# Folding x, divided by the attention gate, into the sums of pair 1 instead of the last pair

## The diff under test

The inverse of the clamped attention gate is made once by VectorE, written to DRAM with the two gates, and read back broadcast to all partitions. In pair 1 (taken out of the loop on GpSimd and VectorE) GpSimd multiplies x by it and adds the product to `acc`, for each of the four sequences. In the last pair `add_gated` is gone; VectorE adds the last output to `acc` and multiplies the sum by the gate. GpSimd's splits of the last FFN weights come earlier in its order. The first FFN group waits for all but one of the remainders (`chunk_lo`) before its gate half and for the last one before its up half. Two more products of zeros stand between the first two transposes of rows.

```diff
-WARM, WARM_ROWS = 13, 3
+WARM, WARM_MID, WARM_ROWS = 13, 2, 3
...
+            sp.wait_ge(ga_inverted, 1)
+            sp.dma_start(gates_dram[2], ga_inverse[:, :]).then_inc(gates_out, 16)
...
-            sp.wait_ge(gates_out, 32)
+            sp.wait_ge(gates_out, 48)
+            sp.dma_start(ga_inverse_bc.rearrange("p b d -> p (b d)"),
+                         gates_dram[2].rearrange("b d -> (b d)").partition_broadcast(P)).then_inc(inverse_in, 16)
...
-            def add_gated(b):
-                pool.wait_ge(outp_added, B * (PAIRS - 2) + b + 1)
-                tiles = slice(2 * b, 2 * b + 2)
-                g = gates_bc[:, 0, b:b + 1, :].broadcast_to([P, 2, D])
-                link(pool.tensor_tensor(acc[:, tiles, :], acc[:, tiles, :], g, ALU.mult))
-                pool.tensor_tensor(x_sb[:, tiles, :], x_sb[:, tiles, :], acc[:, tiles, :], ALU.add)\
-                    .then_inc(xg_ready, 1)
+            def divide_x(b):
+                tiles = slice(2 * b, 2 * b + 2)
+                pool.tensor_tensor(x_sb[:, tiles, :], x_sb[:, tiles, :],
+                                   ga_inverse_bc[:, b:b + 1, :].broadcast_to([P, 2, D]), ALU.mult).then_inc(x_divided, 1)
+            def fold_x(b):
+                tiles = slice(2 * b, 2 * b + 2)
+                pool.wait_ge(x_divided, b + 1)
+                pool.wait_ge(outp_added, b + 1)
+                pool.tensor_tensor(acc[:, tiles, :], acc[:, tiles, :], x_sb[:, tiles, :], ALU.add).then_inc(x_folded, 1)
...
+                    if folding and i == 1:
+                        pool.wait_ge(inverse_in, 16)
+                        divide_x(0)
+                    if folding and i in (2, 4, 6):
+                        fold_x(i // 2 - 1)
+                    if folding and i in (3, 5, 7):
+                        divide_x(i // 2)
+                    if folding and i == 7:
+                        fold_x(3)
...
             def last_pair_of_heads():
-                pool.wait_ge(gates_in, 16)
                 normalise(n0, 0)
-                add_gated(0)
                 normalise(n0 + 1, 1)
                 pool.wait_ge(wffn_in, 16 * PAIRS)
                 split_ffn(pair, 0, base + 1)
                 normalise(n0 + 2, 2)
-                add_gated(1)
+                split_ffn(pair, 1, base + 2)
                 pool.wait_ge(wo_in, 16 * PAIRS)
                 pool.wait_ge(outp_ready, B * pair)
-                split_o(pair, base + 2)
+                split_o(pair, base + 3)
                 normalise(n0 + 3, 3)
-                add_gated(2)
-                add_gated(3)
                 normalise(n0 + 4, 4)
-                split_ffn(pair, 1, base + 3)
+                split_ffn(pair, 2, base + 4)
                 ln2_root(0)
                 normalise(n0 + 5, 5)
                 normalise(n0 + 6, 6)
                 ln2_root(1)
                 normalise(n0 + 7, 7)
-                split_ffn(pair, 2, base + 4)
...
             pair_of_heads(0, True)
-            with pool.Fori(1, PAIRS - 1) as pair:
+            pair_of_heads(1, False, True)
+            with pool.Fori(2, PAIRS - 1) as pair:
                 pair_of_heads(pair, False)
...
             transpose_rows(0, 0)
+            keep_warm(WARM_MID)
             transpose_rows(0, 1)
             keep_warm(WARM_ROWS)
...
                 if g == 0:
                     pe.wait_ge(wffn_split, 2 * KT * F * FFN_PARTS // FFN_STEP)
-                    pe.wait_ge(chunk_lo, 2 * CHUNKS * PAIRS)
+                    pe.wait_ge(chunk_lo, 2 * CHUNKS * PAIRS - 1)
...
                 for kind in range(2):
+                    if g == 0 and kind == 1:
+                        pe.wait_ge(chunk_lo, 2 * CHUNKS * PAIRS)
...
-                dve.wait_ge(xg_ready, b + 1)
                 dve.wait_ge(gates_in, 16)
                 dve.tensor_tensor(acc[:, tiles, :], out_bank[:, :].rearrange("p (t d) -> p t d", t=2),
-                                  gates_bc[:, 0, b:b + 1, :].broadcast_to([P, 2, D]), ALU.mult).then_inc(outp_added, 1)
+                                  acc[:, tiles, :], ALU.add).then_inc(outp_added, 1)
                 dve.wait_ge(outp_added, u + 1)
-                link(dve.tensor_tensor(x_sb[:, tiles, :], x_sb[:, tiles, :], acc[:, tiles, :], ALU.add))
+                link(dve.tensor_tensor(x_sb[:, tiles, :], acc[:, tiles, :],
+                                       gates_bc[:, 0, b:b + 1, :].broadcast_to([P, 2, D]), ALU.mult))
...
+                    if first_pair and i == 4:
+                        dve.wait_ge(gates_row, 1)
+                        dve.reciprocal(ga_inverse[:, :], mod_rows[:, 0, 0, :]).then_inc(ga_inverted, 1)
```

More of the change, by code:

```diff
@@ L89, in adaln_block_kernel @@
         gate_tmp = sb("gate_tmp", [B, 2, D])
+        ga_inverse = sb("ga_inverse", [B, D])
         gates_bc = sb("gates_bc", [P, 2, B, D])
@@ L118, in adaln_block_kernel @@
         acc = sb("acc", [P, NT, D])
+        ga_inverse_bc = wmod_sb[:, 0, :, :].rearrange("p k n -> p (k n)").rearrange("p (b d) -> p b d", b=B)
         tanh_g, gated = wmod_sb[:, 0, :, :], wmod_sb[:, 1, :, :]
@@ L150, in adaln_block_kernel @@
                      (bank[7], 0), (bank[7], D), (bank[5], 0), (bank[6], 0)]
-        gates_dram = nc.dram_tensor("gates_scratch", [2, B, D], F32).ap()
+        gates_dram = nc.dram_tensor("gates_scratch", [3, B, D], F32).ap()
         x_in = [sem(f"x_in{i}") for i in range(3)]
@@ L161, in adaln_block_kernel @@
         mod_psum, mod_copied = sem("mod_psum"), sem("mod_copied")
-        gates_row = sem("gates_row")
+        gates_row, ga_inverted = sem("gates_row"), sem("ga_inverted")
+        inverse_in = sem("inverse_in")
         gates_out, gates_in = sem("gates_out"), sem("gates_in")
@@ L166, in adaln_block_kernel @@
         chain_p = sem("chain_p")
-        xg_ready = sem("xg_ready")
+        x_divided, x_folded = sem("x_divided"), sem("x_folded")
         var_ready, guess_ready = sem("var_ready"), sem("guess_ready")
@@ L260, in _ @@
             sp.wait_ge(gates_row, 2)
+            sp.wait_ge(ga_inverted, 1)
+            sp.dma_start(gates_dram[2], ga_inverse[:, :]).then_inc(gates_out, 16)
             for g in range(2):
                 sp.dma_start(gates_dram[g], mod_rows[:, g, g, :]).then_inc(gates_out, 16)
-            sp.wait_ge(gates_out, 32)
+            sp.wait_ge(gates_out, 48)
+            sp.dma_start(ga_inverse_bc.rearrange("p b d -> p (b d)"),
+                         gates_dram[2].rearrange("b d -> (b d)").partition_broadcast(P)).then_inc(inverse_in, 16)
             sp.dma_start(gates_bc[:, :, :, :].rearrange("p g b d -> p (g b d)"),
-                         gates_dram.rearrange("g b d -> (g b d)").partition_broadcast(P)).then_inc(gates_in, 16)
+                         gates_dram[0:2].rearrange("g b d -> (g b d)").partition_broadcast(P)).then_inc(gates_in, 16)
             with sp.Fori(2, PAIRS) as pair:
@@ L403, in ln2_root, with pair_of_heads @@
                 pool.tensor_tensor(shift, minus_mean, y, ALU.mult).then_inc(root_ready, 1)
-            def pair_of_heads(pair, first_pair):
+            def pair_of_heads(pair, first_pair, folding=False):
                 base = pair * per_pair
@@ L1170, in _, with pair_of_heads @@
             dve.wait_ge(mask_in, 16)
-            def pair_of_heads(pair, first_pair):
+            def pair_of_heads(pair, first_pair, folded=()):
                 for i in range(UNITS):
@@ L1192, in pair_of_heads @@
                         copy_modT(1, bank[7])
+                    if first_pair and i == 4:
+                        dve.wait_ge(gates_row, 1)
+                        dve.reciprocal(ga_inverse[:, :], mod_rows[:, 0, 0, :]).then_inc(ga_inverted, 1)
                     if first_pair and i == 7:
                         dve.wait_ge(acc_zero, 1)
+                    if folded and i in (0, 2, 4, 6):
+                        if folded[i // 2]:
+                            dve.wait_ge(x_folded, folded[i // 2])
                     if first_pair and i in (4, 6):
@@ L1225, in _ @@
             pair_of_heads(0, True)
-            with dve.Fori(1, PAIRS - 1) as pair:
-                pair_of_heads(pair, False)
+            pair_of_heads(1, False, (0, 0, 1, 2))
+            with dve.Fori(2, PAIRS - 1) as pair:
+                pair_of_heads(pair, False, (3, 4, 0, 0))
             last_pair_of_heads()
```

## What the kernel has to compute

```python
sa, ca, ga, sb, cb, gb = split6(silu(c) @ wmod)          # per sequence, 256 wide
ga = (2 * (ga >= 0) - 1) * maximum(abs(ga), 0.25)
gb = (2 * (gb >= 0) - 1) * maximum(abs(gb), 0.25)
h = layernorm(x) * (1 + ca) + sa
x = x + ga * (softmax(mask(q @ k.T * 128 ** -0.5)) @ v @ Wo)   # q, k, v = h @ Wq, h @ Wk, h @ Wv
h = layernorm(x) * (1 + cb) + sb
x = x + gb * ((silu(h @ w_gate.T) * (h @ w_up.T)) @ w_down.T)
```

## Baseline

| what | value |
|---|---|
| median of 3 runs | 393.02 us |
| the profiled execution's own time | 392.68 us |
| its span | 390.9 us |
| TensorE busy | 380.9 us (97%) |
| VectorE busy | 247.7 us (63%) |
| ScalarE busy | 204.8 us (52%) |
| GpSimd busy | 198.5 us (51%) |
| TensorE busy from 300 to 310 us | 7.07 of 10 us |
| TensorE busy from 310 to 320 us | 9.20 of 10 us |
| GpSimd busy from 290 to 300 us | 9.76 of 10 us |
| granted TensorE clock, 8 to 10 us, 10 to 11, 11 to 13, 13 to 14, 14 to 15 us | 1.00, 0.62, 0.50, 0.67, 1.00 |

### Its profile

The page is one execution under the profiler, slowest core; times in us unless marked ns, Lnnn a source line. Parts: engine busy times, 40 slices in busy tenths (PEclk is TensorE's granted clock), DMA queues, the critical chain, the costliest instruction groups (busy, mean ns, idle before and its releaser), DMA issues.

```text
span 390.9 us, 8423 instructions
## 1 busy us (share of the span) xinstructions
PE 380.9 (97%) x2744; PEld 353.0 (90%) x2744; DVE 247.7 (63%) x750; ACT 204.8 (52%) x548; POOL 198.5 (51%) x314
## 2 busy tenths in 40 slices
PE   8999999999999999999999999999998799999996
PEld 6869999989999999999999999999997799999886
DVE  5756666666666666666666666666768867362623
ACT  2556555555555555655555555555555735542420
POOL 2437874554366346435653554366479647422430
PEclk9899999999999999999999999999999999999999
DMA  6800106011210300030103001200100000000001
GB/s 235 293 1 1 29 3 223 8 29 30 92 27 0 112 9 27 0 121 0 27 0 121 0 27 21 99 27 0 40 2 1 2 3 0 2 29 0 28 2 54
DMA packets 7091, 16.80 MB, mean 43 GB/s; under 512 B 792, under 2 KB 1952, under 8 KB 6944
## 3 DMA queue, kind: packets, MB, share of 16 engines
q1 hardware_dynamic: 7072, 16.56, 12.8%
HBM read 15.50 MB, written 1.06 MB: 42 GB/s over the span
## 4 chain that ended last, share of the span: by engine, by line
PE 87%; POOL 6%; DVE 3%; ACT 2%; issue 2%; POOLq 0%; DVEq 0%; ACTq 0%
PE bank L203 25%; PE bank L204 25%; PE bank L205 25%; PE bank L531 2%; PE bank L597 2%; PE bank L600 2%; PE bank L598 2%; POOL acc L387 1%; POOL qkT_lo L484 1%; POOL x_all L388 1%; PE bank L599 1%; PE bank L640 1%; PE bank L515 1%; DVE wmod_sb L1251 1%; PE bank L539 1%
## 5 line engine op out<-in xcount | busy, mean ns | idle before, releaser
L902 ACT ACTIVATE prob<-prob,nmax 128x176 f32<-128x176 f32 (+1 forms) x128 | 59.9, 469 | 83.1 <-DVE nmax L1108 83.1
L311 POOL TENSOR_TENSOR prob<-prob,rinv 128x176 f32<-128x176 f32 x64 | 30.7, 480 | 117.2 <-DVE rinv L1116 117.2
L1122 DVE TENSOR_TENSOR pT_lo<-bank,pT_hi 128x432 fp32r<-128x432 f32 x64 | 38.9, 607 | 29.0 <-ACT pT_hi L908 28.8
L203 PE MATMUL bank<-hT_hi,wqk_hi 128*128 128x512 f32 x124 | 51.7, 417 | 0.0
L1096 DVE TENSOR_TENSOR qkT_lo<-bank,qkT_hi 128x512 fp32r<-128x512 f32 x64 | 43.7, 684 | 9.4 <-ACT qkT_hi L895 9.4
L205 PE MATMUL bank<-hT_hi,wqk_lo 128*128 128x512 f32 x124 | 48.6, 392 | 0.0
L204 PE MATMUL bank<-hT_lo,wqk_hi 128*128 128x512 f32 x124 | 48.5, 391 | 0.0
L908 ACT ACTIVATE pT_hi<-bank 128x432 fp32r<-128x432 f32 x64 | 33.9, 530 | 22.9 <-PE bank L600 22.9
L895 ACT ACTIVATE qkT_hi<-bank 128x512 fp32r<-128x512 f32 x64 | 38.0, 596 | 11.1 <-PE bank L205 8.3
L1108 DVE CUSTOM_DVE_ANT_0 prob<-bank,mask_sb 128x176 f32<-128x176 f32 (+1 forms) x128 | 43.6, 378 | 0.3
L1116 DVE RECIPROCAL rinv<-rsum 128x2 f32<-128x2 f32 x64 | 10.6, 166 | 45.3 <-ACT prob L902 45.2
(11 more groups left out here) (143 smaller groups left out, 1191.6 us busy)
## 6 DMA issues: line engine op xcount, KB each, us to landing
wqk_raw<-in_wattn SPq DMA_DIRECT2D x7, 512.0 KB, 4.2
wffn_raw<-in_wffn SPq DMA_DIRECT2D x8, 384.0 KB, 3.2
wv_raw<-in_wattn SPq DMA_DIRECT2D x8, 256.0 KB, 4.4
wo_raw<-in_wattn SPq DMA_DIRECT2D x8, 256.0 KB, 2.7
wmod_sb<-in_wmod SPq DMA_DIRECT2D x3, 512.0 KB, 5.3
gates_bc<-gates_scratch SPq DMA_DIRECT2D x1, 1024.0 KB, 4.6
out<-acc SPq DMA_DIRECT2D x8, 128.0 KB, 1.9
wqk_raw<-in_wattn SPq DMA_DIRECT2D x2, 256.0 KB, 3.6
```

Source lines behind the costliest of these rows:

```text
L203: pe.matmul(psum, a_hi, b_hi, start=first, stop=False)
L311: pool.tensor_tensor(prob[:, r, 0, 0:REACH], prob[:, r, 0, 0:REACH], rinv[:, r, 0:1].broadcast_to([P, REACH]), ALU.mult)
L902: act.activation(p, p, ACT.Exp, bias=nmax[:, i % 2, t:t + 1], scale=-1.0, accum_out=rsum[:, i % 2, t:t + 1]).then_inc(exp_done, 1)
L1122: dve.tensor_tensor(lo, pT_bank[:, 0:S + REACH], f(hi), ALU.subtract).then_inc(pT_lo, 1)
```

## Timing with the edit

The kernel now needs 0.71% less time.

The kernel after takes 388.92 us (median of 7 runs, 388.55 to 389.92), the kernel before 391.34 us (7 runs, 391.01 to 393.05). The ratio is 0.9929 with a 95% interval of 0.9909 to 0.9948, so the change saves 0.7%, or 2.8 us (0.0071 x 391.34; the two medians by themselves differ by 2.4 us). The profiled execution after took 389.19 us with a span of 387.4 us. The three runs quoted ahead of the prediction gave a median of 393.02 us for the kernel before; with more runs it is 391.34, so 1.7 us of the fall from the earlier number are scatter of the kernel before and no gain.

A forecast was written before the change was run, and what follows sets the result against it. TensorE was taken to bound the kernel, busy 380.9 of 390.9 us. Its three last-pair waits, 3.74 us, less about 0.5 gave 3.2 us; 393.0 less 3.2 made 389.8 us, range 387.8 to 391.9.

The forecast's parts named there:

- main cause: Last pair: GpSimd's foldings of two sequences delay its normalised probabilities; without them it follows VectorE's inverted sums directly.
- First wait: Last pair: TensorE idle 1.41 us for GpSimd's normalised probabilities, just after two sequences' foldings; should vanish.
- Second wait: Last pair: TensorE idle 1.53 us for GpSimd's normalised probabilities; most should go, up to 0.5 us stay.
- Third wait: Last pair, before the first FFN product: TensorE idle 0.80 us for VectorE's remainder of v; covered by twelve gate-half products.
- Foldings in pair 1: Pair 1: GpSimd's eight added operations of about 1.3 us fit its 2.72 us wait for inverted sums, costing nothing.
- Zero products: Start: two products, about 0.9 us in a 0.56 us gap, delay second transposes about 0.35 us; may hold the clock; counted zero.

The follow-up runs named there:

- second comparison: The kernel after, unchanged, run again beside the kernel before on one chip: 388.84 us against 391.71, ratio 0.9920 (0.9903 to 0.9936).

## Afterwards

### Why the prediction was right

The time was forecast at 389.8 us, a gain of 3.2 us from 393.0; measured were 388.92 us and a gain of 2.8 us by the ratio (0.9929, 0.9909 to 0.9948), 3.1 us in a second comparison (388.84 against 391.71 us, ratio 0.9920). The direction and the main cause were right; the base was 1.7 us too high, two steps missed, and two delays were left out of the sum. "Lead" below is how much earlier TensorE reaches the same work than in the trace before.

**Main cause.** In the last pair GpSimd did two foldings, four operations from 295.66 to 301.36 us, ahead of the normalisation of unit 4, which so ended at 302.2 us though its sums had been inverted at 299.06 us. With the foldings put back, and the zero products and the split wait kept, the kernel took 391.11 us against 392.38 for the kernel before (ratio 0.9971); TensorE's waits of 1.41 and 1.53 us were back, and of the 2.6 us of lead that the change gains there none was left. With the kernel before changed in GpSimd's order alone, two of the four foldings moved behind later normalisations, it took 391.01 us against 392.38 (ratio 0.9966), and TensorE gained 2.26 us of the 2.6 by the same place.

**First wait (1.41 us), forecast to vanish.** It did: GpSimd now starts unit 4 at 297.87 us, straight after VectorE's inverse.

**Second wait (1.53 us), forecast to shrink to at most 0.5 us as GpSimd's root of the second layer norm would come earlier.** This step failed. The wait for GpSimd went altogether, but one of 1.16 us took its place, before the output projection, for the remainder of the attention output. VectorE and ScalarE set that one: VectorE does the statistics of the second layer norm and a remainder of v from 298.53 us on and masks unit 5 only at 300.05; ScalarE's exponentials follow until 301.4, and VectorE's remainder ends at 302.17. The prediction had named GpSimd's root as the only thing that could keep a wait there.

**What made up for it.** Two delays that the sum did not hold went as well. TensorE had started the output projection 0.3 us late at 294.90 us, as GpSimd had split its weights (until 294.80) behind two foldings; and it had started a product with v 0.4 us late at 300.00 us, as VectorE's update of x, at 297.35 us beside a folding on GpSimd, took 1.51 us instead of 0.69 and what follows it on VectorE came late. Against that, 0.38 us were lost right behind the second wait: TensorE now came to the transposes of the second layer norm's rows before ScalarE had made them (305.08 us), and started them at 305.13. Step by step the lead changes by 0.35 us at the projection, 2.08 at the first wait with the late product ahead of it, 0.51 at the second and -0.38 at the transposes, together 2.6 us. The foldings' share was forecast at 2.4 us (1.41 + 1.53 - 0.5). The place and the first wait were understood; that the totals come within 0.2 us of each other is luck.

**Third wait (0.80 us), forecast to be covered by the gate half of the first FFN group.** Right: with the full wait put back alone (390.08 us against 392.38, ratio 0.9944) TensorE waits 0.8 us again, and the 0.84 us that the lead gains at that place are gone.

**Foldings in pair 1, forecast to cost nothing.** The eight operations fit: the lead is the same (0.10 us) before and after pair 1. But what feeds them does cost. The reciprocal of the gate, 4x256, takes 1.73 us on VectorE in pair 0 and puts the masking of unit 5 off, by which TensorE loses 0.32 to 0.38 us in each trace of a kernel that has it, and nothing with a copy of 1.19 us in its place (388.25 us against 388.84 with the reciprocal) or in the kernels without it. The prediction left this term out.

**Zero products, counted as zero, with a delay of the second transposes of 0.35 us named.** Where the clock held, the delay isn't there: the second transposes start 1.19 us after the first with and without the products, since their rows are ready only then. In the one trace with the products in which the clock had fallen to 0.50 ahead of them, it is there: the rows were ready at 9.43 us and the transposes started at 9.79. That the clock fell at 10 us in the trace before was a property of that execution: without the products it stayed at 1.00 in two traces, and with them it fell in one of five. Without them the kernel after took 389.29 us, ratio 0.9932 (0.9910 to 0.9954). So their term is nothing within what was measured; an effect of up to some 0.4 us, by making the fall rarer, stays open.

The terms then are 2.6 + 0.8 - 0.4 = 3.0 us, against 2.8 and 3.1 measured. Between the two first traces the span fell by 3.5 us: 0.5 us of that is the lead at the start, where the clock had fallen in the trace before, and 3.0 us are these terms.

### What to carry to other kernels

When work in an in-order queue stands ahead of what the busiest engine waits for, price first a change of its order alone: here it gave 2.3 us of lead at that place. Moving it far away gave 0.3 us more, as a split of weights no longer stood behind it, and spared a loss of 0.8 us: at its nearer new place it ran beside a VectorE operation of two SBUF tiles and held it up by 0.9 us. Then look at what prepares the moved work: one 1.7 us operation of four rows on VectorE took back 0.4 of 3.4 us. And before explaining a start-up difference between two traces, look at whether several executions of the same kernel show it.

### What the runs showed of the hardware

VectorE and GpSimd hold each other up. In the kernel before VectorE's update of x started at 297.35 us, during a GpSimd operation that ended at 298.31, and itself ended at 298.86, 0.55 us later; alone it takes 0.69 us. GpSimd's next operation, begun at 298.27, then took 1.74 instead of 1.29 us. In the run with the order changed, a VectorE subtraction of two SBUF tiles took 1.56 instead of 0.66 us and again ended 0.55 us after GpSimd's. The Trainium skill, "SBUF — State Buffer", section "SBUF: two separate sides", states that VectorE and GpSimd arbitrate for one pair of ports as an exclusive lock held for a whole instruction, which a VectorE operation with two SBUF inputs needs too. These rows agree: the one that began later ended late by 0.45 to 0.9 us, as if it did its work only after the other had ended. An operation of the same size that reads one of its tiles from a PSUM bank, where TensorE leaves its results, was not held up: in pair 1 of the kernel after this one began at 68.14 us, during the folding operation of GpSimd that ran from 67.65 to 68.94 us, and took its usual 0.69 us:
```profile
68.14 0.69 DVE L1115 TENSOR_TENSOR qkT_lo<-bank,qkT_hi 128x512 fp32r<-128x512 f32 x1 [0.25 <-ACT qkT_hi L914]
```
So a folding cost something here only where VectorE's operation beside it read two tiles of SBUF.

TensorE's granted clock between 8 and 14 us is not a property of the kernel. It fell to 0.50, that is 1.2 GHz, in the trace before and in the second trace after, and stayed at 1.00 (2.4 GHz) in the other traces, the kernel after in its first trace among them. Over the timed executions at 1.00 and at 0.994 to 0.996 the span of the kernel after was 386.7 to 386.9 and 387.5 to 388.1 us. Such a difference is not seen in every kernel: with the foldings back in the last pair two of the four executions at 0.996 had the shortest spans of all ten, 388.5 and 388.8 us. Ahead of both falls TensorE did the 16 products of four columns, from about 6.5 to 8.8 us; it did the same in the traces without a fall. The Trainium skill, "TensorE: Matmul & The Clock Gate", Part 1, states that in sustained matmul activity the point at which the clock changes varies from run to run. These traces show that more than the point varies: in some executions of a kernel the clock fell there and in others it did not.

A further level, a mean clock of 0.991 in 13 of 27 executions of the kernel before, had spans of 389.8 to 390.5 us, against 389.8 and 389.9 us in the two at 1.00. Where in the kernel the clock is low in these was not seen, as none of them was profiled.
